# Attention and feed-forward: preparation of each stage in a new order, scale and shift in PSUM, one power per norm, first stage from PSUM

**Profiler page.** One profiled execution on the slowest core, in us unless ns is written; L12 is line 12 of the kernel. 1 busy time (PEld: TensorE's weight loads), 2 busy tenths in 40 slices (PEclk: granted clock), 3 DMA queues, 4 the chain that ended last, 5 costly groups with the idle time before them and its releaser, 6 DMA issues. The chain is left out here.

```text
span 1076.5 us, 29797 instructions
## 1 busy us (share of the span) xinstructions
PE 943.2 (88%) x12378; PEld 631.0 (59%) x12378; DVE 732.7 (68%) x1789; ACT 478.1 (44%) x889; POOL 564.5 (52%) x519
## 2 busy tenths in 40 slices
PE   3598987699999999999989968889999899998786
PEld 3377776455555555555434426677777667776554
DVE  5635455557676767767866656778787777777664
ACT  2232223132323233233222216677777677775652
POOL 3688801033434343434545555666766666667763
PEclk9555555589999999999999988999999999998998
DMA  9120024232222222322344410000000000000001
GB/s 251 34 74 1 2 50 86 57 84 76 63 80 65 79 60 80 82 62 79 98 103 118 118 39 2 2 2 3 3 3 3 2 3 3 3 3 2 2 2 40
DMA packets 46205, 51.68 MB, mean 48 GB/s; under 512 B 22102, under 2 KB 36727, under 8 KB 46071
## 3 DMA queue, kind: packets, MB, share of 16 engines
q1 hardware_dynamic: 43152, 48.78, 17.6%
q10 hardware_dynamic: 2918, 1.01, 0.5%
HBM read 48.20 MB, written 1.57 MB: 46 GB/s over the span
## 5 line engine op out<-in xcount | busy, mean ns | idle before, releaser
L712 POOL TENSOR_TENSOR ex<-ex,xn 128x512 f32<-128x512 f32 x128 | 162.4, 1269 | 224.2 <-ACT thcb L960 109.3
L960 ACT ACTIVATE thcb<-ps 128x512 f32<-128x512 f32 x132 | 78.9, 598 | 207.0 <-PE ps L1787 206.0
L793 POOL TENSOR_TENSOR wu<-encC,wu 128x1024 f16<-128x1024 f32 x64 | 137.4, 2161 | 57.8 <-ACT encC L1028 57.8
L1794 PE MATMUL ps<-ex,wd 128*128 128x512 f32 x256 | 138.8, 625 | 0.5 <-DVE xT L1385 0.5
L1373 DVE SCALAR_TENSOR_TENSOR ex<-thcb,ps 128x512 f32<-128x512 f32 x132 | 90.6, 686 | 59.6 <-ACT thcb L960 55.6
L1787 PE MATMUL ps<-xnT,wg 128*128 128x512 f16 x384 | 105.3, 383 | 2.1 <-DVE ex L1379 2.0
L1732 PEld LDWEIGHTS ps<-eb,encC 128*128 128x128 f16 x3072 | 86.8, 99 | 32.1 <-DVE eb L1242 19.5
L1787 PE MATMUL ps<-xnT,wu 128*128 128x512 f16 x384 | 104.1, 380 | 0.0
L1021 ACT CAST wu<-ps 128x1024 f16<-128x1024 f32 x64 | 64.9, 1015 | 85.1 <-PE ps L1878 85.1
L787 POOL TENSOR_TENSOR wd<-wd,a_sum 128x512 f32<-128x512 f32 x64 | 66.5, 1042 | 67.2 <-DVE a_sum L1494 67.2
L1843 PE MATMUL ps<-wg,M 128*128 128x128 f16 x1536 | 97.3, 221 | 2.1 <-DVE wg L1463 2.1
(11 more groups left out here) (309 smaller groups left out, 1792.7 us busy)
## 6 DMA issues: line engine op xcount, KB each, us to landing
xn<-coef_rows SPq DMA_DIRECT2D x128, 256.0 KB, 3.9
thcb<-in_L_ffn_Wg SPq DMA_DIRECT2D x8, 256.0 KB, 3.2
thcb<-in_L_ffn_Wu SPq DMA_DIRECT2D x8, 256.0 KB, 3.3
wd<-in_L_ffn_Wd SPq DMA_DIRECT2D x2, 1024.0 KB, 10.2
xtok<-in_x SPq DMA_DIRECT2D x4, 256.0 KB, 6.1
thcb<-in_ctx SPq DMA_DIRECT2D x2, 512.0 KB, 11.3
wu<-in_L_xcond_attn_wq SPq DMA_DIRECT2D x2, 512.0 KB, 11.0
wu<-in_L_xcond_attn_wk SPq DMA_DIRECT2D x2, 512.0 KB, 10.6
```

The source lines that it names most:

```text
L712: nc.gpsimd.tensor_tensor(hid[:, side(m, n), :], gu[:, side(m, n), :], other, ALU.mult)\
L793: nc.gpsimd.tensor_tensor(z[:, 1, 8 * u:8 * u + 8, :], a_Zc[:, u], z[:, 0, 8 * u:8 * u + 8, :], ALU.subtract)\
L960: nc.scalar.activation(th[:, side(m, n), :], bank(side(m, n)), ACT.Tanh, scale=0.5 / WSCALE)\
L1794: mm(bank(5), wd[:, n, :] if n < PAIRS else swd[:, :], hid[:, side(m, n), :], start=(n == 0), stop=(n == UNITS - 1)).then_inc(s["y_ready"], 1)
```

**Starting point.**

| what | before |
|---|---|
| median of 3 runs | 1079.64 us (1079.47 to 1080.21) |
| profiled execution | 1078.22 us, span 1076.5 us |
| TensorE matmul busy | 943.2 us (88%) |
| VectorE busy | 732.7 us (68%) |
| ScalarE busy | 478.1 us (44%) |
| GpSimd busy | 564.5 us (52%) |
| granted TensorE clock, 600 to 900 us | 0.97 |

**Computes.**

```python
def _layernorm(x, axis=-1, eps=1e-05):
    m = jnp.mean(x, axis=axis, keepdims=True)
    v = jnp.var(x, axis=axis, keepdims=True)
    return (x - m) / jnp.sqrt(v + eps)

# transformer block, called with x = _layernorm(x), t = cond[:, None, :], context = ctx
def adaln(x, t, w, b):
    emb = t @ w + b
    scale, shift = jnp.split(emb, 2, axis=-1)
    return layernorm(x) * (1.0 + scale) + shift

h1 = adaln(x, t, norm1_w, norm1_b)
x = mha(h1, h1, attn1_wq, attn1_wk, attn1_wv, attn1_wo, attn1_bo) + x
h2 = adaln(x, t, norm2_w, norm2_b)
x = mha(h2, context, attn2_wq, attn2_wk, attn2_wv, attn2_wo, attn2_bo) + x
h3 = adaln(x, t, norm3_w, norm3_b)
u = h3 @ ff_w1 + ff_b1
a, gate = jnp.split(u, 2, axis=-1)
x = a * jax.nn.gelu(gate, approximate=False) @ ff_w2 + ff_b2 + x

# the whole
x = x + _L0_xcond_ref(_layernorm(x, axis=-1), cond_1024, ctx_1024, ...)
x = x + _L0_ffn_ref(_layernorm(x, axis=-1), ...)
x = x + _L1_xcond_ref(_layernorm(x, axis=-1), cond_1024[:, None, :], ctx_1024, ...)
x = x + _L1_ffn_ref(_layernorm(x, axis=-1), L1_ffn_weight, L1_ffn_disha)
```

**Modification.** The last addition of expert outputs is done in two pieces, the eight batches of the first stage ahead of the rest, and TensorE starts its transposes after the first piece. In the first stage the statistics and the normalisation read the transposed rows in PSUM, and ScalarE's copy of them comes after the normalisation. For self-attention the combined factor of the two norms is worked out as (var + eps (var + eps)) to the power -1/2, with the other power behind its release. Scale and shift come together, the scaled product being written back to PSUM. In item 1 of a stage the gather comes ahead of the normalisation, and the second sum behind it. The sums of `f_x3` are made earlier and in other memory. In the feed-forward `f_norm1(1)` comes ahead of the first gelu, the transposes of the second norm and the last matmuls one unit later, and so do their copies.

```diff
--- before.py
+++ after.py
@@ -218,6 +218,8 @@
         wd_f = wd[:, :, :].rearrange("p a b -> p (a b)")
 
 
+        STAGES = ((0, 0), (1, 0), (0, 1), (2, 0), (1, 1), (3, 0), (2, 1), (3, 1))
+        ITEMS = 4 * len(STAGES)
         few = sfc[:, :, :].rearrange("p n e -> p (n e)")
         FF = CH * FC
         FF_LAG = 2
@@ -240,7 +242,7 @@
         xT_f = xT[:, :, :].rearrange("p b t -> p (b t)")
         f_h32, f_n2T = xT_f[:, 0:CT], xT_f[:, CT:2 * CT]
         f_hs = [xT_f[:, (2 + i) * CT:(3 + i) * CT].bitcast(F16).rearrange("p (x n) -> p x n", x=2) for i in range(2)]
-        f_x3 = [tiles(ctxT[:, k * CT:(k + 1) * CT]) for k in range(CH)]
+        f_x3 = [tiles(v) for v in (Hc[:, :, :].rearrange("p t b -> p (t b)"), blocks[:, :], ctxT[:, 0:CT], ctxT[:, CT:2 * CT])]
         f_split = [(w1[:, i * CT:(i + 1) * CT], [w1h[:, x, i * CT:(i + 1) * CT] for x in range(2)]) for i in range(2)]
         f_split.append((w2.rearrange("p c n -> p (c n)"), [w2h[:, x, :] for x in range(2)]))
 
@@ -258,6 +260,7 @@
 
         LAST_BANK = 7
 
+        X3_AT = {4 * STAGES.index((0, 1)) + 7: 0, 4 * STAGES.index((1, 1)) + 7: 1, ITEMS - 4: 2}
         F_NT = {FC * (k - 1) + 1 if k > 1 else 2: k for k in range(1, CH)}
 
         def f_tok(t, k):
@@ -282,8 +285,6 @@
 
         enc_f = encC[:, :, :, :].rearrange("p x j d -> p (x j d)").bitcast(F32)
         QUADS = NPAIR // 4
-        STAGES = ((0, 0), (1, 0), (0, 1), (2, 0), (1, 1), (3, 0), (2, 1), (3, 1))
-        ITEMS = 4 * len(STAGES)
         a_Gs = [t.bitcast(F16).rearrange("p (x b h q) -> p x b h q", x=2, b=2, q=64)
                 for t in (wg_f[:, 0:2048], ex[:, 0:4, :].rearrange("p a b -> p (a b)"))]
         a_h = wg_f[:, 2048:3072].bitcast(F16).rearrange("p (r x t) -> p r x t", r=2, x=2)
@@ -761,15 +762,14 @@
                 if a:
                     nc.gpsimd.tensor_tensor(r2, r0, rsqrt, pow_).then_inc(s["a_rstd"], 1)
                     return
+                a_settle(nc.gpsimd.tensor_tensor(r1, r0, eps, mul))
+                a_settle(nc.gpsimd.tensor_tensor(r1, r1, var, add))
+                nc.gpsimd.tensor_tensor(r2, r1, rsqrt, pow_).then_inc(s["a_rstd"], 1)
                 a_settle(nc.gpsimd.tensor_tensor(r0, r0, rsqrt, pow_))
-                a_settle(nc.gpsimd.tensor_tensor(r1, r0, r0, mul))
-                a_settle(nc.gpsimd.tensor_tensor(r1, r1, var, mul))
-                a_settle(nc.gpsimd.tensor_tensor(r1, r1, eps, add))
-                a_settle(nc.gpsimd.tensor_tensor(r1, r1, rsqrt, pow_))
-                nc.gpsimd.tensor_tensor(r2, r1, r0, mul).then_inc(s["a_rstd"], 1)
 
             def prep_xin(k):
                 g, a = STAGES[k]
+                pool.wait_ge(s["a_x2"], g + 1)
                 xin, x2 = (t[:, 4 * g:4 * g + 4, :] for t in (a2tok, x2tok))
                 a_settle(nc.gpsimd.tensor_tensor(xin, x2, a_mv[:, :, 0].unsqueeze(2).broadcast_to([P, 4, P]), ALU.subtract))
                 nc.gpsimd.tensor_tensor(xin, xin, a_rs[:, 0, :].unsqueeze(2).broadcast_to([P, 4, P]), ALU.mult)\
@@ -842,6 +842,8 @@
                 Z_low(n, 1)
                 if n == ITEMS - 3:
                     f_rstd1(0)
+                if n == ITEMS - 1:
+                    f_rstd1(1)
                 if ahead and j == 1:
                     prep_rstd(k + 1)
                 normalise(n, 0)
@@ -850,10 +852,8 @@
                     (prep_c if STAGES[k + 1][1] else prep_xin)(k + 1)
                 if n == ITEMS - 2:
                     f_hi_lo(0)
-                if n == ITEMS - 1:
-                    f_rstd1(1)
-                if n >= ITEMS - 4 and n < ITEMS - 1:
-                    f_x3_sum(n - (ITEMS - 4))
+                if n in X3_AT:
+                    f_x3_sum(X3_AT[n])
 
             for u in range(FF + FF_LAG):
                 k, c = divmod(u, FC)
@@ -865,7 +865,7 @@
                     f_hi_lo(F_NT[u])
                 if c == 0 and k + 2 < CH:
                     f_rstd1(k + 2)
-                if u == FC + 2:
+                if u == FC + 3:
                     f_x3_sum(CH - 1)
             f_rstd2(CH - 1)
 
@@ -986,6 +986,8 @@
             def prep_x2(k):
                 g = STAGES[k][0]
                 act.wait_ge(s["a_x2T"], g + 1)
+                if k == 0:
+                    act.wait_ge(s["a_nrm"], 1)
                 nc.scalar.copy(x2tok[:, 4 * g:4 * g + 4, :], bank(6 if k < 2 else 7).rearrange("p (j d) -> p j d", d=P))\
                   .then_inc(s["a_x2"], 1)
 
@@ -1104,9 +1106,10 @@
                     Z_high(n + 1, 1)
                     Z_copy(n + 1, 1)
 
+            f_norm1(1)
             for u in range(FF + FF_LAG):
                 k, c = divmod(u, FC)
-                if c == 1 and k >= 2:
+                if c == 2 and k >= 2:
                     f_n2T_in(k - 2)
                 if u < FF:
                     f_gelu(u)
@@ -1115,12 +1118,11 @@
                     PT_high(ITEMS - 1, 1)
                 if u < FF:
                     f_hid_hi(u)
-                if u == 0:
-                    f_norm1(1)
                 if u in F_NT:
                     f_h_hi(F_NT[u])
                 if c == 2 and k + 2 < CH:
                     f_norm1(k + 2)
+            f_n2T_in(CH - 2)
             f_n2T_in(CH - 1)
 
 
@@ -1382,8 +1384,10 @@
                 dve.wait_ge(s["y_ready"], (m + 1) * UNITS)
                 dst = xT[:, :, bass.ds(m * SPC, SPC)].rearrange("p b t -> p t b")
                 dve.wait_ge(s["x1T_ready"], parts_done(m))
-                V.tensor_tensor(dst, dst, bank(5).rearrange("p (t b) -> p t b", b=B), add)\
-                 .then_inc(s["x2_ready"], 1)
+                y = bank(5).rearrange("p (t b) -> p t b", b=B)
+                for b in (range(0, B),) if m < CH - 1 else (range(0, 8), range(8, B)):
+                    b = slice(b[0], b[-1] + 1)
+                    V.tensor_tensor(dst[:, :, b], dst[:, :, b], y[:, :, b], add).then_inc(s["x2_ready"], 1)
 
             for at, k, st, place in schedule():
                 if st == 0 and place == 0:
@@ -1417,14 +1421,22 @@
             def a_settled():
                 dve.wait_ge(s["a_dve"], a_chain[0])
 
+            def prep_rows(k, j):
+                g, a = STAGES[k]
+                if k == 0:
+                    return bank(6)[:, j * P:(j + 1) * P]
+                return (a2tok if a else x2tok)[:, 4 * g + j, :]
+
             def prep_stats(k):
                 g, a = STAGES[k]
                 if a:
                     dve.wait_ge(s["a_res"], 1 + STAGES.index((g, 0)))
+                elif k == 0:
+                    dve.wait_ge(s["a_x2T"], 1)
                 else:
                     dve.wait_ge(s["a_x2"], g + 1)
                 for j in range(4):
-                    a_mark(V.bn_stats(a_st[:, j, :], (a2tok if a else x2tok)[:, 4 * g + j, :]))
+                    a_mark(V.bn_stats(a_st[:, j, :], prep_rows(k, j)))
                 if k and STAGES[k - 1][1] == 0:
                     dve.wait_ge(s["a_xin"], STAGES[k - 1][0] + 1)
                 a_settled()
@@ -1436,27 +1448,23 @@
                 last.then_inc(s["a_stats"], 1)
 
             def prep_norm(k):
-                g, a = STAGES[k]
                 dve.wait_ge(s["a_rstd"], k + 1)
                 if k:
                     dve.wait_ge(s["a_nT"], k)
                 for j in range(4):
-                    last = V.tensor_scalar(a_nrm[:, j, :], (a2tok if a else x2tok)[:, 4 * g + j, :], a_mv[:, j, 0:1],
-                                           a_rs[:, 2, j:j + 1], sub, mul)
+                    last = V.tensor_scalar(a_nrm[:, j, :], prep_rows(k, j), a_mv[:, j, 0:1], a_rs[:, 2, j:j + 1], sub, mul)
                     if j < 3:
                         a_mark(last)
                 last.then_inc(s["a_nrm"], 1)
 
-            def prep_h32(k, part):
+            def prep_h32(k):
                 g, a = STAGES[k]
                 scale, shift = (ss[:, 2 * a + i, 8 * g:8 * g + 8].unsqueeze(2).broadcast_to([P, 8, 64]) for i in range(2))
-                h8 = a_h32.rearrange("p (b t) -> p b t", t=64)
+                n8, h8 = (v.rearrange("p (b t) -> p b t", t=64) for v in (bank(7), a_h32))
                 dve.wait_ge(s["a_nT"], k + 1)
-                if part == 0:
-                    V.tensor_tensor(h8, bank(7).rearrange("p (b t) -> p b t", t=64), scale, mul).then_inc(s["a_hm"], 1)
-                else:
-                    dve.wait_ge(s["a_hm"], k + 1)
-                    V.tensor_tensor(h8, h8, shift, add).then_inc(s["a_h32"], 1)
+                V.tensor_tensor(n8, n8, scale, mul).then_inc(s["a_hm"], 1)
+                dve.wait_ge(s["a_hm"], k + 1)
+                V.tensor_tensor(h8, n8, shift, add).then_inc(s["a_h32"], 1)
 
             def prep_h_low(k):
                 dve.wait_ge(s["a_h_hi"], k + 1)
@@ -1525,19 +1533,15 @@
                     dve.wait_ge(s["f_rstd1"], k - 1)
                 f_stats(1, k, f_tok(a2tok, k), "f_stats1")
 
-            def f_scale(k):
-                scale = ss[:, 4, 8 * k:8 * k + 8].unsqueeze(2).broadcast_to([P, 8, T])
```

(47 more changed lines are left out.)

**Predicted.** The prediction took TensorE's waits to bound the kernel from the attention on. Savings of 4.0 + 4.9 + 0.7 + 4.0 = 13.6 us, a quarter given back, left about 10 us off: 1069.5 us, range 1063 to 1076 us.

**Outcome.** Faster: a run takes 2.7% less time than it did.

| what | before | after |
|---|---|---|
| median | 1079.56 us (1078.63 to 1080.21, 4 runs) | 1051.19 us (1047.64 to 1052.16, 4 runs) |
| ratio | | 0.9732, 95% interval 0.9707 to 0.9756 |
| profiled execution, span | 1076.5 us | 1050.4 us |
| TensorE busy | 943.2 us | 939.3 us |
| granted clock, 650 to 1025 us | 0.97 | 0.99 |

A forecast was written before the change was run, and what follows sets the result against it.

The forecast's parts named there:

- What bounds the kernel: From the attention on, TensorE sets the time; a change there is worth the waits that it takes away.
- The start of attention: TensorE's 8.6 us wait for the first normalised tile: shorter chain, one power, faster normalisations and split add take 4.0 us off.
- The later stages: Seven later attention stages: transposes start 0.7 us sooner each, 4.9 us; the first feed-forward norm gains 0.7 us likewise.
- The releaser in the row: Later stages: TensorE's seven waits, 13.3 us, put down to gathered output, the gather standing behind sum, reciprocal and normalisations.
- the sum: The forecast's addition of savings in attention's start, later stages, first feed-forward norm and feed-forward: 4.0 + 4.9 + 0.7 + 4.0 us.
- A quarter, 3.4 us, given back: A quarter of the 13.6 us returns as new waits for low halves, which GpSimd and VectorE deliver hardly in time.
- Feed-forward, put at 4.0 us: Second norm's transposes lose most of 3.5 us of their 7.6 us wait; earlier first norm saves 1.0 of 3.1 us.
- a tail of 4.1 us: Feed-forward: the part of the second norm's 7.6 us transposes wait that was expected to stay.
- The strongest way to the other side: Later sum makes GpSimd's normalisation delay Z's low halves; output matmuls wait 2 us more in eight stages, near 1083 us.

**Why the prediction was wrong.**

The main cause of the measured 28 us is the order of three steps on VectorE in item 1 of each stage: gather, normalisations, then the second sum, in place of sum, normalisations, gather. With that order alone put into the kernel before, it took 1057.9 us beside 1078.8 us, 20.9 us less; and of the 22.8 us that the traces of before and after differ by between the first and the last item of attention, it gains 21.7. The parts of the change don't add up, though: with the old order put back into the changed kernel 12 us were lost, since the single power already holds the longest stage wait at 1.8 us there, and the shift has been moved away from where it collided.

- **What bounds the kernel: right.** TensorE's waits were taken as what a change is worth, and the waits that shrank are where the time went. But a wait was counted at its own length. It cost more, by what it set off.

- **The start of attention, put at 4.0 us: right.** Copy out of the chain, one power for two, normalisations from PSUM and the split addition were to give 4.0 us; the traces differ by 0.8 us ahead of the first transposes and 2.7 us between them and attention's first item, 3.5 us. The parts inside it were not tried one by one, but for the powers: with two of them in the changed kernel the first item of attention started 0.9 us later.

- **The later stages, put at 0.7 us each: the step that failed.** The size was that of the sum alone, 0.68 us, that no longer stands ahead of the transposes; the four normalisations were left in at the 1.80 us that they took before. They cost 1.11 us. The rest was time in which VectorE stood behind GpSimd's normalise, which the sum just ahead of them had released. The new order puts the sum behind the normalisations, and so GpSimd's 1.04 us too. Each of the five stages whose groups of matmuls ran at full speed in the kernel before gained 1.46 to 1.48 us, twice the forecast. That the two block one another was shown apart: with VectorE's order unchanged and GpSimd's normalise made to wait, four normalisations took 1.08 us, the seven stages waited 8.2 us in place of 13.3, and the kernel took 1066.1 us beside 1077.8.
- **The shift behind GpSimd: missing too.** Three times in the kernel before, each time one item behind slow groups of matmuls, VectorE's shift took 2.2 to 2.5 us in place of 0.68. Its place in the program was the same in all stages. Where the groups ran at full speed it started 0.18 us ahead of GpSimd's low half of Z; behind the first slow ones it started 0.33 us after it, and stood until GpSimd's 2.13 us were over. Those three items were 2.04 us longer each, 6.1 us, part of it slow clock. With the order alone no shift of attention was over 0.69 us; with scale and shift alone moved to item 1, the collisions went but the slow clock stayed, and the kernel gained 3.5 us. Where the shift came first, GpSimd, the later one, took 2.50 us for 2.13. The Trainium skill, "SBUF — State Buffer", section "Who interferes with whom", says that the order of issue decides who blocks; the traces agree on this too, with 2.35 us for the shift where it came second and 2.50 us for GpSimd where it did.

- **The releaser in the row, taken as the cause: a trap that the sum only half avoided.** The waits of 13.3 us are put down to the gather, because it stood last on VectorE. With the gather alone moved to the front, the seven waits came to 13.4 us, ended by the normalisations, and the kernel took 1075.1 us beside 1077.8.

- **A quarter, 3.4 us, given back as new waits for low halves: wrong in attention, near in feed-forward.** The output matmuls' waits fell from 14.9 to 10.7 us; only in feed-forward did 2.7 us of new waits for low halves come up.

- **Feed-forward, put at 4.0 us: too large.** From the last item on, 1.6 us were gained. More of the old waits went than was put down: the second norm's transposes wait 2.5 us in place of 7.6, where a tail of 4.1 us was taken to stay, and the 3.1 us ahead of the other norm's transposes, of which 1.0 was to go, went altogether. But the sum had nothing for the waits that came up instead: 2.9 us ahead of the last attention output's transposes (0.7 before), behind which six matmuls took 2.77 us in place of 1.46; 1.5 us ahead of one unit's first matmuls; and the 2.7 us more for the low halves of the hidden units. One of those, 1.12 us, stands behind the sums of the last chunk, 1.27 us each, on GpSimd. The granted clock over the 64 us behind the last item's start is 0.95 before and after. How much each of the three moves there is worth was not tried alone.

- **The strongest way to the other side** was that the later sum would hold up the low halves of Z; that wait did not appear among TensorE's waits after the change, nor with the order alone.

By size: predicted 13.6 us before the part given back, measured in the traces 28.0. The stages of attention account for 17 of the missing us (22.8 for 5.6), feed-forward takes 2.4 back, the start 0.5.

The single power matters little by itself, 2 to 3 us with the old chain put back, but it has a part in the slow clock: with the old order in the changed kernel the longest stage wait was 1.8 us, and no group was slow behind it. Only behind the 2.5 us ahead of the first feed-forward norm's transposes were groups slow, and the kernel took 1063.3 us.

**What to carry to other kernels.**

Before a duration goes into a sum, compare the least and the greatest duration of that instruction in the trace: a VectorE instruction that takes 0.33 us most of the times and 1.07 us at others may be waiting inside its own row, and the row above or below it, on GpSimd, shows for whom. What ends last in a wait need not be what made it long; take the whole run of instructions ahead of it, and ask which of them frees another engine to collide with the next. A wait of TensorE costs more than its length where the clock falls behind it, and timing that is then 0.5 us off can turn a harmless order of two engines into a block, so shortening the longest wait can be worth more than its row says. And experiments with single parts don't add up where several of them shorten the same wait: the order gave 20.9 us when put in alone, and cost 12 us when taken out last.

**What the runs showed of the hardware.**

- VectorE and GpSimd block one another within an instruction, and the time is booked as busy. Four `tensor_scalar` of 128x128 took 1.08 to 1.11 us alone, 1.80 us beside one GpSimd instruction of 1.04 us, and 2.11 us beside two. A `tensor_tensor` of 128x512 with both inputs in SBUF took 2.35 us in place of 0.68 behind one of 2.13 us. With its first input in PSUM it took 0.69 to 0.70 us each time, also beside GpSimd:

```profile
672.92 1.04 POOL L787 TENSOR_TENSOR wd<-wd,a_sum 128x512 f32<-128x512 f32 x1 [1.76 <-DVE a_sum L1502]
673.55 0.69 DVE L1467 TENSOR_TENSOR wd<-ps,ss 128x512 f32<-128x512 f32 x1
```

- In stages built alike the groups behind a wait of 2.13 us were slow and those behind 1.82 us weren't; behind 1.96 us they were at full speed in one stage of the kernel before (1.46 us for six matmuls), and slow in the same stage with only scale and shift moved (2.19 us). With the gather alone moved, the groups behind six waits of 1.91 us were at full speed, and those behind one of 1.99 us slow. A few tenths of wait went with 0.5 to 1.3 us more for six matmuls; what decided at the same length is not shown.
- GpSimd's power on 128x4 elements took 1.01 us, its sums and products of the same size 0.20 us.
